# Output weights split in pieces over three stretches of the last batch, adapter products inside the first output tile, last tiles' norms interleaved

**Profile.** The page is one execution under the profiler, slowest core; times in us unless marked ns, Lnnn a source line. Parts: engine busy times, 40 slices in busy tenths (PEclk is TensorE's granted clock), DMA queues, the critical chain, the costliest instruction groups (busy, mean ns, idle before and its releaser), DMA issues.

```text
span 1924.4 us, 28054 instructions
## 1 busy us (share of the span) xinstructions
PE 1872.6 (97%) x9512; PEld 1541.3 (80%) x9512; DVE 1234.8 (64%) x2111; ACT 1169.2 (61%) x2055; POOL 708.5 (37%) x720
## 2 busy tenths in 40 slices
PE   7999999999999999999999999999999999999897
PEld 5888888888888788977779777788777798777576
DVE  4665656566566712578865688745788656888654
ACT  5666656666566633467775577764677755777510
POOL 5666757667576522112103012121121030113720
PEclk8999999999999999999999999999999999999999
DMA  4100101001010244200002001111001023000220
GB/s 171 28 28 29 47 10 52 27 27 44 11 54 13 106 190 137 57 5 17 28 20 71 19 9 28 28 39 55 5 17 28 20 78 133 9 17 14 85 83 28
DMA packets 59584, 89.85 MB, mean 47 GB/s; under 512 B 7254, under 2 KB 42454, under 8 KB 58720
## 3 DMA queue, kind: packets, MB, share of 16 engines
q1 hardware_dynamic: 59488, 88.57, 14.5%
HBM read 67.52 MB, written 21.03 MB: 46 GB/s over the span
## 4 chain that ended last, share of the span: by engine, by line
PE 53%; DVE 4%; ACT 1%; issue 1%; DMA 1%; SPq 0%; ACTq 0%; POOLq 0%
PE b_o_ps L1237 16%; PE b_s L1224 15%; PE b_s L1175 6%; PE b_s L1179 6%; PE b_m L1195 5%; PE b_m L1256 3%; DVE b_mx L1436 1%; DVE b_pr L1061 1%; PE b_s L1277 1%; DMA a_hid<-x_t 1%; DVE c_x L1501 0%; PE b_x L1206 0%; ACT b_pr L1055 0%; ACT b_pf L1356 0%; DVE b_v L1429 0%
## 5 line engine op out<-in xcount | busy, mean ns | idle before, releaser
L1237 PE MATMUL b_o_ps<-b_pr,b_v 128*97 128x512 f32 (+1 forms) x1440 | 375.9, 394 | 7.2 <-DVE b_pr L1061 6.6
L1224 PE MATMUL b_s<-b_q,b_kt 97*128 97x512 f32 (+1 forms) x1440 | 375.0, 394 | 0.0
L1061 DVE TENSOR_TENSOR b_pr<-b_pf,b_pr 128x1024 fp32r<-128x1024 f32 (+1 forms) x256 | 321.3, 1255 | 63.1 <-ACT b_pr L1055 62.8
L1436 DVE TENSOR_REDUCE b_mx<-b_m 128x1 f32<-128x1024 f32 (+1 forms) x256 | 286.8, 1120 | 108.4 <-PE b_m L1195 107.7
L1356 ACT ACTIVATE b_pf<-b_s 128x1024 f32<-128x1024 f32 (+1 forms) x256 | 247.8, 968 | 128.1 <-PE b_s L1224 127.9
L1237 PEld LDWEIGHTS b_o_ps<-b_pr,b_v 128*97 128x97 f32 (+1 forms) x1440 | 231.7, 162 | 106.9 <-issue 15.8
L1224 PEld LDWEIGHTS b_s<-b_q,b_kt 97*128 97x128 f32 (+1 forms) x1440 | 262.4, 185 | 62.1 <-issue 0.8
L1540 POOL TENSOR_TENSOR b_y<-b_recs,b_o 96x512 f32<-96x512 f32 x32 | 42.4, 1325 | 723.8 <-ACT b_recs L1378 723.8
L1055 ACT ACTIVATE b_pr<-b_pf 128x1024 fp32r<-128x1024 f32 (+1 forms) x256 | 257.6, 1006 | 46.1 <-PE b_o_ps L1237 42.8
L445 PE MATMUL a_ring<-a_xt,w_a 128*128 128x512 f32 x1128 | 278.0, 397 | 0.0
L445 PEld LDWEIGHTS a_ring<-a_xt,w_a 128*128 128x128 f32 x1128 | 208.2, 190 | 40.8
(11 more groups left out here) (119 smaller groups left out, 2662.2 us busy)
## 6 DMA issues: line engine op xcount, KB each, us to landing
hraw<-in_ctx_t SPq DMA_DIRECT2D x92, 128.0 KB, 2.4
raw_a<-in_w_qkv SPq DMA_DIRECT2D x30, 384.0 KB, 3.3
raw_a<-in_w_o SPq DMA_DIRECT2D x32, 256.0 KB, 3.1
queries<-a_q SPq DMA_DIRECT2D x24, 256.0 KB, 2.0
b_qraw<-queries SPq DMA_DIRECT2D x16, 384.0 KB, 3.9
attended<-b_y SPq DMA_DIRECT2D x32, 192.0 KB, 2.1
c_yraw<-attended SPq DMA_DIRECT2D x3, 1536.0 KB, 7.4
x_t<-a_xt SPq DMA_DIRECT2D x2, 2048.0 KB, 8.2
```

The source lines that it names most:

```text
L1061: dve.tensor_tensor(pr[0:rows, k % 2, LO, 0:n], pf[0:rows, k % 2, 0:n], f(pr[0:rows, k % 2, HI, 0:n]), ALU.subtract).then_inc(p_lo.sem, 1)
L1224: mm = pe.matmul(ps_s[k % 2][0:rows, i * BANK:(i + 1) * BANK], kt[:, kv, a, t0:t0 + rows], q[:, kv % 2, m, hp * BANK:(hp + 1) * BANK], sta ...
L1237: mm = pe.matmul(ps_o[0:HD2 + 1, :], v[0:rows, slot(g // 2), a, t, :], pr[0:rows, k % 2, m, i * BANK:(i + 1) * BANK], start=t == 0 and s = ...
L1436: dve.reduce_max(mx[:, g % 2, t, half:half + 1], ps_m[:, 0:MAXW[half][1]], X).then_inc(mx_made.sem, 1)
```

**Starting point.**

- median of 3 runs: 1925.98 us (1923.11 to 1930.21)
- the profiled execution: 1926.29 us
- its span, first to last instruction: 1924.4 us
- TensorE busy: 1872.6 us (97%)
- VectorE, ScalarE, GpSimd busy: 1234.8, 1169.2, 708.5 us
- mean granted clock of TensorE: 0.993 of full speed

**Computes.**

```python
x = _layernorm(x + _L0_attn_ref(x, L0_attn_w_qkv, L0_attn_w_o), axis=-1)
x = _layernorm(x + _L0_xattn_ref(x, ctx_4096, L0_xattn_Wq, L0_xattn_Wk, L0_xattn_Wv, L0_xattn_Wo), axis=-1)
x = _layernorm(x + _L0_ffn_ref(x, L0_ffn_lora_A, L0_ffn_lora_B, L0_ffn_W, L0_ffn_bias, L0_ffn_lora_weights), axis=-1)
```

```python
hidden = jnp.concatenate([context, latents], axis=1)
k = (hidden @ Wk.T).reshape(b, s_len, KV, HD)
v = (hidden @ Wv.T).reshape(b, s_len, KV, HD)
scores = jnp.einsum('bkgqd,bksd->bkgqs', q, k) * scale
attn = jax.nn.softmax(scores.astype(jnp.float32), axis=-1).astype(q.dtype)
...
return out @ Wo.T
```

**Change tried.** Six edits, all in cross-attention and the tail. (1) In each batch's projections two of the coarse maxima move back: the third from before the second value projection of chunk 4 to before the first key projection of chunk 5, the fourth by one key projection; and VectorE's low parts of the last two projections move behind the eighth maximum and behind the next group's first. (2) GpSimd's split of the spare queries is listed one step later and waits for two more scores. (3) The last batch's pieces are parted in `wo2` (weights) and `y2` (attended values) and spread over groups 2, 4 to 5, and 6 to 7; each stretch waits only for the value products of the groups before it, since the memory of one head's keys and values is free by then. (4) The adapters' matmuls stand ahead of and in the middle of output tile 0; the sums, high and low parts of the feed-forward weights follow at once, in a memory of their own, and ScalarE takes one square root early. (5) GpSimd's low parts of `c_y` for a later batch wait until the first norm of the tile before is written. (6) `turn` comes one twelfth of a tile earlier, and the last three tiles' second norms are laid between one another on VectorE; the last feed writes another bank (`fed`).

```diff
-    before = {x: i for i, x in enumerate([("k", 4, 1)] + [("v", 4, t) for t in TILES_OF_CHUNK[4]] + [("k", 5, 1)])}
+    before = {x: i for i, x in enumerate([("k", 4, 1), ("v", 4, TILES_OF_CHUNK[4][0]), ("k", 5, 0), ("k", 5, 2)])}
...
+def pieces_by_group():
+
+    return {2: [("wo2", k) for k in (0, 1, 9, 10, 11)],
+            4: [("wo2", k) for k in (2, 3, 4)] + [("y2", k) for k in range(7)],
+            6: [("wo2", k) for k in (5, 6, 7, 8)] + [("y2", k) for k in range(7, FT)]}
...
-        if g in (2, 4) and j == 1:
+        if g in (2, 4) and j == 2:
             s += [("queries", g // 2 + 1, "spare")]
         if g in (3, 5) and j == 6:
             s += [("hidden", g // 2 - 1, "spare", "next")]
-        if last and work and (g == GROUPS - 2 and j >= 2 or g == GROUPS - 1):
+        work = pieces.get(g // 2 * 2)
+        if last and work and (g % 2 or j >= 3):
             s += [work.pop(0)]
...
+        def fed(t):
+
+            return ps_f[t % 2] if t < TILES - 1 else ps_y[t % 2 - 1]
...
+                        sp.wait_ge(y_lo, FT)
                         load_attended(1)
...
+                    if t == 0:
+                        adapters(0)
+                        pe.wait_ge(wo_lo, FT)
+                        pe.wait_ge(y_lo, FT)
-                    if k == FT - 3 and t:
+                    if k == FT - 4 and t:
                         turn(t - 1)
+                    if t == 0 and k == FT // 2:
+                        adapters(2)
...
-            def adapters():
-
-                pe.wait_ge(lb_done, 1)
-                pe.wait_ge(exp_done.sem, exp_done.at(END, STEPS))
-                for c in range(C):
+            def adapters(c0):
+
+                if c0 == 0:
+                    pe.wait_ge(lb_done, 1)
+                    pe.wait_ge(exp_done.sem, exp_done.at(END, STEPS - 1))
+                for c in (c0, c0 + 1):
...
             run(pe, handle)
-            adapters()
...
                     high_part(act, b, arg[0])
+                    if b == END:
+                        for c in range(C):
+                            act.wait_ge(w_sum, c + 1)
+                            act.activation(ws[:, HI, c, :], wt[:, c, :], ACT.Copy).then_inc(w_hi, 1)
...
+                    if (b, k) == (END, STEPS - 1):
+
+                        act.activation(std[:, 1:2], idf[:, 0:1], ACT.Sqrt)
...
+            def turned_high(t):
+                act.wait_ge(turned, t + 1)
+                if t >= 2:
+                    act.wait_ge(f_full, t - 1)
+                act.activation(x2t[t % 2][:, HI, :], ps_t[:], ACT.Copy).then_inc(t_hi, 1)
...
+                if which == 0 and t < TILES - 1:
+                    turned_high(t)
+                if (t, which) == (TILES - 3, 1):
+                    turned_high(TILES - 1)
...
+                    if arg[0] < NP - 2:
+                        project_low(arg[0], b)
...
+                    if (g, i) in ((0, 7), (1, 0)):
+                        project_low(NP - 2 + g, b)
...
+                    if kind == "split" and b == END:
+                        for c in range(C):
+                            dve.wait_ge(w_full, c + 1)
+                            dve.tensor_tensor(wt[:, c, :], ps_w[c % 2], wt[:, c, :], ALU.add).then_inc(w_sum, 1)
...
+            for i, (t, which) in enumerate(norms):
+                last = t == TILES - 1
+                if which == 0 and t:
+                    split_turned(t - 1)
+                if which == 0 and last:
+                    add_bias(TILES - 3)
+                    add_bias(TILES - 2)
+                if which == 1 and not TILES - 3 <= t < TILES - 1:
+                    add_bias(t)
+                add(i)
+                if (t, which) == (TILES - 2, 1):
+                    split_turned(TILES - 1)
+                normalise(i)
...
+                elif kind == "split" and b == END:
+                    for c in range(C):
+                        pool.wait_ge(w_hi, c + 1)
+                        pool.tensor_tensor(ws[:, LO, c, :], wt[:, c, :], f(ws[:, HI, c, :]), ALU.subtract).then_inc(w_lo, 1)
...
+                    pool.wait_ge(wo_hi, w_order.index(k) + 1)
+                    pool.tensor_tensor(wo_s[:, k, LO, :], woraw[:, k, :], f(wo_s[:, k, HI, :]), ALU.subtract).then_inc(wo_lo, 1)
+                elif kind == "y2":
+                    k = arg[0]
+                    pool.wait_ge(late_in.sem, 16 * len(last_loads))
+                    pool.wait_ge(pv_done.sem, pv_done.at(b, free_at(step)))
+                    pool.tensor_copy(y_in0[:, k, HI, :], y_first[:, k, :]).then_inc(y_hi, 1)
+                    pool.wait_ge(y_hi, y_order.index(k) + 1)
+                    pool.tensor_tensor(y_in0[:, k, LO, :], y_first[:, k, :], f(y_in0[:, k, HI, :]), ALU.subtract).then_inc(y_lo, 1)
...
-                        pool.wait_ge(s_made.sem, s_made.at(b, (kv - 1) * 2 * PAIRS))
+                        pool.wait_ge(s_made.sem, s_made.at(b, (kv - 1) * 2 * PAIRS + 2))
...
+                    if k == 0:
+
+                        pool.wait_ge(normed, nth[(2 * b - 2, 0)] + 1)
```

More of the change, by code:

```diff
@@ L851, in projection_steps @@
     return s + [("row", 0)]
+def pieces_by_group():
+    return {2: [("wo2", k) for k in (0, 1, 9, 10, 11)],
+            4: [("wo2", k) for k in (2, 3, 4)] + [("y2", k) for k in range(7)],
+            6: [("wo2", k) for k in (5, 6, 7, 8)] + [("y2", k) for k in range(7, FT)]}
 def attention_steps(last):
     s = []
[L857 removed]
+    pieces = pieces_by_group()
     for k in range(STEPS):
@@ L956, in cross_attention @@
         assert 4 * 5 * D <= v_head
-        y_in1 = over(w_mem, "c_y1", [P, 2, FT, T], F32R)
-        y_c = (y_in0, y_in1)
-        y_later = over(-(-(kt_mem + 3 * 4 * 2 * S2) // 64) * 64, "c_yraw", [P, FT, T])
-        x1 = over(q_mem, "c_x1", [P, TILES, D])
-        bias_s = over(qraw_mem, "c_bias", [P, D])
+        y_in1 = over(w_mem, "c_y1", [P, FT, 2, T], F32R)
+        assert y0_mem == early_mem + 4 * 2 * FT * D
+        for g0, tiles in pieces_by_group().items():
+            for what, n in tiles:
+                start = (early_mem if what == "wo2" else y0_mem) + n * 4 * 2 * (D if what == "wo2" else T)
+                stop = start + 4 * 2 * (D if what == "wo2" else T)
+                heads = g0 // 2
+                assert all(stop <= low or start >= high for h in range(heads, KV2) for low, high in (
+                    (v_mem + v_head * ((h + 1) % KV2), v_mem + v_head * ((h + 1) % KV2 + 1)),
+                    (kt_mem + 4 * 2 * S2 * h, kt_mem + 4 * 2 * S2 * (h + 1))))
+        y_c = (y_in0, y_in1)
+        y_later = y_first
+        ws_mem = -(-(kt_mem + 3 * 4 * 2 * S2) // 64) * 64
+        ws = over(ws_mem, "c_ws", [P, 2, C, D], F32R)
+        x1 = over(ws_mem + 4 * 2 * C * D, "c_x1", [P, TILES, D])
+        bias_s = over(qraw_mem + 4 * D, "c_bias", [P, D])
+        assert ws_mem + 4 * 2 * C * D >= q_mem and ws_mem + 4 * (2 * C + TILES) * D <= qraw_mem + 4 * D
         z = over(pf_mem, "c_z", [P, 2, D])
-        ws = over(pr_mem, "c_ws", [P, 2, C, D], F32R)
         lw = sb("c_lw", [P, 1])
@@ L990, in cross_attention, with free_at @@
         y_made = sem("b_y_made", GROUPS, 1)
+        pieces = pieces_by_group()
+        w_order = [k for tiles in pieces.values() for what, k in tiles if what == "wo2"]
+        y_order = [k for tiles in pieces.values() for what, k in tiles if what == "y2"]
+        def free_at(piece):
+            return next(g for g, tiles in pieces.items() if piece in tiles) * PAIRS
         names = ("lw_in bias_in lb_done w_full w_sum w_hi w_lo wo_hi wo_lo y_in y_hi y_lo y_full turned t_hi t_lo "
@@ L1469, in split_turned, with add_bias, add @@
                 dve.tensor_tensor(x2t[t % 2][:, LO, :], ps_t[:], f(x2t[t % 2][:, HI, :]), ALU.subtract).then_inc(t_lo, 1)
-            for i, (t, which) in enumerate(norms):
-                s = i % 2
+            def add_bias(t):
+                dve.wait_ge(turned, t + 1)
+                dve.tensor_tensor(x2[:, t % 3, :], x2[:, t % 3, :], bias_s[:], ALU.add).then_inc(biased, 1)
+            def add(i):
+                t, which = norms[i]
                 if which == 0:
-                    if t:
-                        split_turned(t - 1)
                     dve.wait_ge(y_full, t + 1)
@@ L1489, in _, with normalise @@
                         dve.wait_ge(out_done[t % 2], 16 * (t // 2))
-                    dve.tensor_tensor(z[:, t % 2, :], ps_f[t % 2], x2[:, t % 3, :], ALU.add).then_inc(z_done, 1)
-                    row = z[:, t % 2, :]
+                    dve.tensor_tensor(z[:, t % 2, :], fed(t), x2[:, t % 3, :], ALU.add).then_inc(z_done, 1)
+            def normalise(i):
+                t, which = norms[i]
+                s = i % 2
+                row = z[:, t % 2, :] if which else x2[:, t % 3, :]
                 dve.wait_ge(z_done, i + 1)
```

89 lines of the change are left out of this document (28 added, 61 removed).

**After the run.** The kernel now needs 1.5% less time.

The changed kernel takes 1896.65 us (median of 4 executions, 1896.40 to 1897.26), the kernel before, on the same chip, 1924.55 (4 executions, 1919.96 to 1930.21). The ratio is 0.9854, 95% interval 0.9827 to 0.9882: 27.9 us or 1.5% faster, where 27.7 were forecast. The profiled execution of the change has a span of 1894.6 us against 1924.4.

What follows compares the result with a forecast made beforehand. TensorE was taken as the bound, busy 1872.6 of 1924.4 us, so only waits and slow running could be regained: 6.4 + 1.9 + 2.0 + 10.4 + 1.6 + 5.4 = 27.7 off 1926.3, 1898.3 in the median's terms, range 1892 to 1904.

Steps and rivals of the forecast that it cites:

- Projections: End of each batch's projections: three TensorE waits go, 1.77 us a batch; 6.4 us taken between bounds of 0 and 7.1.
- a wait costs its shown idle time plus about 0.15: All TensorE waits: modelled matmul ends lie about 0.15 us late, so each wait costs that much more than shown.
- Query splits: Group boundaries with GpSimd's query split: a wait of 0.4 us goes at five of eight; 1.9 us taken, bounds 0 and 2.0.
- Pieces: Last batch's groups: the last group gives 3.4 us back, the stretches in earlier groups lose 1.4; net gain 2.0 us.
- The rival by which each stretch costs 4.2: Last batch's groups: pieces in steps with maxima lose 4.2 us each, 11 more than taken; 1909 us, chance 0.10.
- Start of the tail: From the tail's start to the first feed's end: 35.9 us become 25.5, with a 0.5 wait left; 10.4 back.
- edit 5 keeps GpSimd's next run behind this norm: Tail's first norm: GpSimd's next run is made to wait, so the norm is not held; otherwise 6.2 us lost again.
- Tiles 1 to 4: Tail, between turn and feed: twelve matmuls instead of nine cover the turned tile's split; 0.4 us a tile, 1.6 in all.
- The end: Last feed: starts 4.3 us earlier and runs at full clock, 3.0 instead of 4.32; 5.4 back, bounds 4.3 and 5.7.
- the projection waits only move: Rival at the projections' end: VectorE and ScalarE become the bound of the first scores, 6.4 us less gained; 1905, chance 0.08.
- the first norm is held all the same: Rival at the tail's start: GpSimd's scaling or weights' low parts hold the norm, 6.2 + 2.4 us lost; 1907, chance 0.06.
- the slower one: Rival: GpSimd's runs hold VectorE's subtraction for their whole length, 35 us lost against 27.7 gained; 1933, chance 0.03.

**Why the prediction was right, step by step.**

The time was right to 2 us, and partly by luck: three terms were off by 0.7 to 1.0 in different directions, and in the profiles two things that no term names nearly cancel, 2.5 gained at transfers and 1.9 lost at the first projections.

*Projections, 6.4 forecast, 7.85 by the leads, 7.4 by undoing.* The mechanism is shown for all three waits. The term was too small: the waits cost 1.84 a batch, a little over the 1.77 that the prediction called the bound. The step that is off is "a wait costs its shown idle time plus about 0.15", and only for the first wait, where 0.43 cost 0.72; the other two cost 0.59 and 0.52, where it said 0.58 and 0.61. The leads agree with the 7.4 only by chance. By the same comparison of matmuls the three waits are about 7.2 of them. Another 2.5 are the last chunk's key projection, late in the kernel before by 0.36, 0.86, 0.80 and 0.45 in the four batches against the changed kernel (in batch 0, against the one without edit 5), where TensorE waited for transfers in batches 1 to 3 (in all, times, longest):

```profile
PE b_s L1175 <- DMA a_hid<-x_t: 1.3, 4, 0.4
```

And 1.9 are lost at the slow first projections of the last section. That edit 1 gave the 2.5 is not shown: with it undone the projection is late by 0.19 in batches 1 and 2, and in kernels that do not differ ahead of it, it starts 0.6 earlier (the adapters behind the products) and 0.7 later (no piece in step 4) in the last batch.

*Query splits, 1.9 forecast, 1.0 by undoing.* The failed step is that in batches 0 to 2 the context split at the second boundary "stays" and so counts for nothing. Before, both of GpSimd's splits fell into one wait at that boundary. Now the context split still makes TensorE wait there, and the queries' split costs 0.2 more inside the group, as shown above. The larger sum lay in the split that was left alone: moving it gives 2.5.

*Pieces, 2.0 forecast (3.4 back, 1.4 lost).* 3.62 came back by the leads, and the groups ahead cost 1.4 by the undone edit. The sizes are about right, but the place is not: I expected the runs of `y2` pieces to meet a boundary, and it was the weight piece in the step with the spread, three times 0.43. The rival by which each stretch costs 4.2 fell: it costs 0.46.

*Start of the tail, 10.4 forecast, 10.53.* The first turn stood where the sum put it. But "edit 5 keeps GpSimd's next run behind this norm" names a guard that is not needed here: without it nothing is lost, since with the adapters inside tile 0 GpSimd's run on `c_ws` is long over and its next run, which waits for ScalarE, starts behind the norm (by 0.09). With the adapters behind the products it is edit 5 that counts, and 1.5 are lost. Each edit alone takes the long hold away; together they give 1.5 more than edit 5 alone. The prediction gave one sum for both and did not ask what either does alone.

One of its readings was off, without effect on the sum. GpSimd's run on `c_ws` stood ahead of the run in the earlier trace rows:

```profile
1817.20 5.05 POOL L1556 TENSOR_TENSOR c_ws<-wt,c_ws 128x512 fp32r<-128x512 f32 x4
```

The norm started at 1820.35 during the third of these four, which ended at 1821.0. So a hold for one instruction would have ended there, not at 1822.23, and four more instructions went first, not three.

*Tiles 1 to 4, 1.6 forecast, 0.92 by the leads, 0.85 by undoing.* The term's size was wrong: nine matmuls cost 0.33, 0.30, 0.26 and 0.10 a tile more than twelve, not 0.4. With twelve, the feed of tile 4 still starts 0.26 late, and tile 0 does better with nine by 0.15.

*The end, 5.4 forecast, 5.6 by the leads, 5.9 by undoing.* Both parts are as worked out, the start and the clock. The order on VectorE and ScalarE is the cause.

Of the other rivals, "the projection waits only move" and "the first norm is held all the same" fell, and so did the slower one: VectorE's subtraction is slowed beside GpSimd (2.07 and 1.75 in the rows above), but not held for the length of a run.

**What to carry to other kernels.**

In this kernel, what a VectorE instruction lost beside GpSimd's run hung on when it was asked for: look for a pause in that run, or make one; two edits that do so need not be worth the sum of their parts. Before spreading small work over a loop, look for the step in which every engine already has something extra, and leave that step out. And compare stretches between the same instructions rather than whole times, once an edit is worth less than the untouched code's own scatter.
